# Two of the 24 output chunks of a convolution computed by three direct taps beside a minimal-filtering chunk, on eight cores

**Trace summary.** One profiled execution on the slowest core, in us unless ns is written; L12 is line 12 of the kernel. 1 busy time (PEld: TensorE's weight loads), 2 busy tenths in 40 slices (PEclk: granted clock), 3 DMA queues, 4 the chain that ended last, 5 costly groups with the idle time before them and its releaser, 6 DMA issues.

```text
span 1573.6 us, 19817 instructions; the slowest of 8 cores (1564.2 to 1573.6 us)
## 1 busy us (share of the span) xinstructions
PE 1457.1 (93%) x7088; PEld 661.0 (42%) x7088; DVE 798.2 (51%) x1377; ACT 233.9 (15%) x653; POOL 141.8 (9%) x256
## 2 busy tenths in 40 slices
PE   2678999999999999999999999469999999999996
PEld 0223444444444444444444445225444444444443
DVE  6997766667666666665254876342121121121144
ACT  0000000000000000000464654121010010010034
POOL 1001111111111111113000000000000000000000
PEclk9879999999999999999999999779999999999998
DMA  8855777767777777778977254781246246246237
GB/s 225 231 139 90 115 116 113 117 113 114 117 112 113 117 112 116 115 113 138 170 113 154 84 171 92 161 169 33 42 80 117 49 76 121 49 73 121 52 145 285
DMA packets 64673, 188.16 MB, mean 120 GB/s; under 512 B 6594, under 2 KB 6722, under 8 KB 64578
## 3 DMA queue, kind: packets, MB, share of 16 engines
q0 software_dynamic: 42448, 130.04, 51.3%
q1 hardware_dynamic: 22130, 56.85, 10.9%
HBM read 300.12 MB, written 16.78 MB: 201 GB/s over the span
## 4 chain that ended last, share of the span: by engine, by line
PE 84%; DVE 7%; DMA 6%; issue 2%; ACT 1%; ACTq 0%; SPq 0%; DVEq 0%; POOLq 0%
PE psA L286 19%; PE psB L286 19%; PE psB L448 14%; PE psA L448 14%; PE psA L407 5%; PE psA L373 4%; PE psA L385 2%; DMA bias_b<-projb 2%; DMA bias_a<-projb 2%; PE psB L428 2%; PE psA L397 2%; DMA xs<-xT 1%; DVE xt L623 1%; DVE xt L621 1%; DVE xt L622 1%
## 5 line engine op out<-in xcount | busy, mean ns | idle before, releaser
L286 PE MATMUL psA<-xt,wraw 128*128 128x512 bf16 x768 | 241.0, 392 | 61.4 <-DVE wab L635 60.0
L286 PE MATMUL psA<-xt,wab 128*128 128x512 bf16 x768 | 238.0, 393 | 0.0
L286 PE MATMUL psB<-xt,wraw 128*128 128x512 bf16 x768 | 231.7, 379 | 1.2 <-DVE wab L635 1.2
L286 PE MATMUL psB<-xt,wab 128*128 128x512 bf16 x768 | 228.4, 379 | 0.0
L448 PE MATMUL psA<-wfs,x1ta 128*128 128x512 bf16 x1024 | 228.2, 379 | 0.0
L631 DVE TENSOR_TENSOR w<-wraw 128x512 f32<-128x512 bf16 x192 | 132.6, 690 | 187.7 <-DMA wraw<-cw 183.8
L448 PE MATMUL psB<-wfs,x1tb 128*128 128x512 bf16 x1024 | 226.2, 379 | 0.0
L847 POOL DMA_DIRECT2D wraw<-cw x192 | 101.5, 529 | 627.2 <-PE psA L286 353.3
L448 PEld LDWEIGHTS psB<-wfs,x1tb 128*128 128x128 bf16 x1024 | 100.1, 98 | 120.9
L448 PEld LDWEIGHTS psA<-wfs,x1ta 128*128 128x128 bf16 x1024 | 99.7, 98 | 117.2
L286 PEld LDWEIGHTS psA<-xt,wraw 128*128 128x128 bf16 x768 | 77.3, 101 | 161.4 <-issue 77.0
(11 more groups left out here) (105 smaller groups left out, 1007.0 us busy)
## 6 DMA issues: line engine op xcount, KB each, us to landing
wraw<-cw POOLq DMA_DIRECT2D x192, 384.0 KB, 4.8
wfs<-Wp POOLq DMA_DIRECT2D x32, 1024.0 KB, 8.9
xs<-xT SPq DMA_DIRECT2D x32, 513.0 KB, 9.5
xst<-xn SPq DMA_DIRECT2D x16, 1024.0 KB, 8.1
out<-stg SPq DMA_DIRECT2D x32, 512.0 KB, 4.2
pjw<-projw POOLq DMA_DIRECT2D x8, 1024.0 KB, 46.5
wqb<-wq POOLq DMA_DIRECT2D x4, 512.0 KB, 11.6
wkb<-wk POOLq DMA_DIRECT2D x2, 1024.0 KB, 24.4
```

The lines of the kernel that those rows point to most:

```text
L286: mm = e.matmul(pbank((oc % 2) * 4 + comp), w, xt_ap(dc, comp), start=(dc == 0), stop=(dc == DC - 1))
```

**Old kernel.**

| What | Value |
|---|---|
| Busy, share of the span: TensorE, VectorE, ScalarE, GpSimd | 93%, 51%, 15%, 9% |
| First matmul starts | 26.08 us |
| First x tiles transformed from | 7.51, 11.02, 17.18, 21.32 us |
| Matmul busy in 26 to 131 us, granted clock | 72.03 us of 105, 0.82 |
| Matmul busy in 137 to 200 us, granted clock | 63.00 us of 63, 1.00 |
| VectorE busy in 26 to 131 us | 100.53 us |
| DMA engines busy in 26 to 131 us | 0.71, at 178 GB/s |
| x loads | 32 of 513 KB, 9.5 us to landing |
| Weight loads of the convolution | 192 of 384 KB; 9.2 us to landing up to 130 us, 4.8 us over the whole run |

**Reference program.**

```python
x = lax.conv_general_dilated(inputs, conv_w, window_strides=(1,), padding='SAME', dimension_numbers=('NWC', 'WIO', 'NWC')) + conv_b
q, k, v = jnp.split(x, 3, axis=-1)
...
x = _layernorm(x + attn(x), axis=-1)     # x: (4, 2048, 4096), conv_w: (3, 4096, 3072)
x = _layernorm(x + ffn(x), axis=-1)
```

**Modification.** Output chunks 1 and 2 are computed by direct taps: ScalarE copies each x tile to bf16 (8 buffers), and three taps by two halves of 512 columns are accumulated in two banks per chunk, so such a piece is 24 matmuls on weights as they were loaded, with no weight transform. They run beside chunk 0, which stays with minimal filtering, so three output chunks are made while x loads, in the order 1, 2, 0 within each group. ScalarE writes their results with the bias. The remaining 21 chunks run as before; the x slots go from 8 to 6. An x slot is now free when it is both transformed and copied. The casts, products and waits are all in the diff.

```diff
--- before.py
+++ after.py
@@ -22,7 +22,8 @@
 NT = 8
 NP = 4
 NSLOT = 4
-NXS = 8
+NXS = 6
+NXP = 8
 NU = 16
 NCH = 8
 NWS = 6
@@ -55,9 +56,13 @@
 OFF_BIASA = RING + 24576
 OFF_JUNK = OFF_BIASA + 2048
 
-PIECES = [(oc, g) for g in range(8) for oc in range(2)]
-PIECES += [(oc, g) for oc in range(2, QC) for g in range(8)]
+PIECES = [(oc, g) for g in range(8) for oc in (1, 2, 0)]
+PIECES += [(oc, g) for oc in range(3, QC) for g in range(8)]
 NPC = len(PIECES)
+PLAIN = (1, 2)
+MIN_OC = [0] + list(range(3, QC))
+W_COUNT = [sum(oc not in PLAIN for oc, g in PIECES[:p + 1])
+           for p in range(NPC)]
 
 DENSE = [("q", 0, i) for i in range(8)] + [("k", 0, i) for i in range(8)]
 DENSE += [("v", 0, i) for i in range(8)] + [("q", 1, i) for i in range(8)]
@@ -158,8 +163,10 @@
     junk = sb("junk", OFF_JUNK, (128, 512), BF16)
 
     xt = sb("xt", XT, (128, DC * 4 * TH), BF16)
-    xs = [sb(f"xs{i}", REG1 + 8192 + i * 4128, (128, T + 2), F32)
+    xs = [sb(f"xs{i}", REG1 + 6144 + i * 4128, (128, T + 2), F32)
           for i in range(NXS)]
+    xp = [sb(f"xp{i}", REG1 + 6144 + NXS * 4128 + i * 2080, (128, T + 2),
+             BF16) for i in range(NXP)]
     wraw = [sb(f"wraw{i}", RING + i * 5120, (128, 3 * NP * 128), BF16)
             for i in range(NSLOT)]
     wab = [sb(f"wab{i}", RING + i * 5120 + 3072, (128, 2 * NP * 128), BF16)
@@ -224,7 +231,7 @@
         "const_ld", "bv_ld", "wk0_ld", "wk1_ld", "wv0_ld", "wv1_ld",
         "wo0_ld", "wo1_ld", "at_ld", "xn0_ld", "xn1_ld", "bi0_ld", "bi1_ld",
         "bm0_ld", "bm1_ld",
-        "prep_v", "xt_v", "w02_v", "wab_v", "piece_t", "u2_a", "ysum_v",
+        "prep_v", "xt_v", "xp_a", "cd_a", "w02_v", "wab_v", "piece_t", "u2_a", "ysum_v",
         "conv_v", "qk_t", "qk_a", "vt_t", "vt_v", "wo_t", "wo_a", "pj_t",
         "px_v", "pj_v", "sc_t", "max_v", "exp_a", "rcp_v", "pn_v", "tp_t",
         "pte_v", "o_t", "oev_a", "sq1_a", "ln_v", "var_v", "lnv_a", "rs_a",
@@ -265,14 +272,34 @@
                                   (dc % 8) * TH + t * 128 + 128]
 
     def tensor_prog(e):
-        for p, (oc, g) in enumerate(PIECES):
-            e.wait_ge(sem["wab_v"], p + 1)
-            if p < 16:
-                if oc == 0:
-                    e.wait_ge(sem["xt_v"], 4 * NP * (g + 1))
+        def plain_piece(p, oc, g):
+            raw, b0 = wraw[p % NSLOT], 4 + 2 * (oc - 1)
+            e.wait_ge(wraw_ld[p % NSLOT], 16 * (p // NSLOT + 1))
+            for c in range(NP):
+                dc = g * NP + c
+                if oc == PLAIN[0]:
+                    e.wait_ge(sem["xp_a"], dc + 1)
+                for tap in range(3):
+                    for h in range(2):
+                        mm = e.matmul(
+                            pbank(b0 + h),
+                            raw[:, (tap * NP + c) * 128:
+                                (tap * NP + c + 1) * 128],
+                            xp[dc % NXP][:, h * TH + tap:h * TH + tap + TH],
+                            start=(dc == 0 and tap == 0),
+                            stop=(dc == DC - 1 and tap == 2))
+            mm.then_inc(sem["piece_t"], 1)
+
+        def min_piece(p, oc, g):
+            raw, ab = wraw[p % NSLOT], wab[p % NSLOT]
+            e.wait_ge(sem["wab_v"], W_COUNT[p])
+            if oc == 0:
+                e.wait_ge(sem["xt_v"], 4 * NP * (g + 1))
             elif g == 0:
-                e.wait_ge(sem["conv_v"], 2 * (oc - 1))
-            raw, ab = wraw[p % NSLOT], wab[p % NSLOT]
+                if oc == 3:
+                    e.wait_ge(sem["cd_a"], 4)
+                else:
+                    e.wait_ge(sem["conv_v"], 2 * max(oc - 3, 1))
             for c in range(NP):
                 dc = g * NP + c
                 for comp in range(4):
@@ -288,11 +315,17 @@
                                   start=(dc == 0), stop=(dc == DC - 1))
             mm.then_inc(sem["piece_t"], 1)
 
+        for p, (oc, g) in enumerate(PIECES):
+            if oc in PLAIN:
+                plain_piece(p, oc, g)
+            else:
+                min_piece(p, oc, g)
+
         def scores(u):
             b, half, t = u // 2, u // 8, (u // 2) % 4
             if u == 0:
                 e.wait_ge(sem["const_ld"], 128)
-                e.wait_ge(sem["conv_v"], 48)
+                e.wait_ge(sem["conv_v"], 44)
             else:
                 e.wait_ge(sem["exp_a"], u)
             e.wait_ge(sem["qk_a"], 16 if half == 0 else 32)
@@ -361,7 +394,7 @@
                 name, value = evac_count(G - 4)
                 e.wait_ge(sem[name], value)
             else:
-                e.wait_ge(sem["conv_v"], 46)
+                e.wait_ge(sem["conv_v"], 42)
             if kind in "qk":
                 if kind == "q":
                     e.wait_ge(wq_ld[i // 2], 16)
@@ -492,11 +525,23 @@
                         ff_lora(c, half, t)
 
     def scalar_prog(e):
+        for dc in range(DC):
+            e.wait_ge(xs_ld[dc % NXS], 16 * (dc // NXS + 1))
+            if dc >= NXP:
+                e.wait_ge(sem["piece_t"], 3 * ((dc - NXP) // NP) + 2)
+            e.activation(xp[dc % NXP][:, :], xs[dc % NXS][:, :], AF.Copy
+                         ).then_inc(sem["xp_a"], 1)
         e.wait_ge(sem["const_ld"], 128)
-        for oc in range(QC):
-            e.wait_ge(sem["piece_t"], 15 + oc if oc < 2 else 8 * oc + 8)
-            if oc >= 1:
-                e.wait_ge(sem["conv_v"], 2 * oc)
+        for oc in PLAIN:
+            e.wait_ge(sem["piece_t"], 21 + oc)
+            for h in range(2):
+                e.activation(raw_ap(oc, h), pbank(4 + 2 * (oc - 1) + h),
+                             AF.Identity, bias=convb[:, oc:oc + 1], scale=1.0
+                             ).then_inc(sem["cd_a"], 1)
+        for k, oc in enumerate(MIN_OC):
+            e.wait_ge(sem["piece_t"], 24 + 8 * k)
+            if k >= 1:
+                e.wait_ge(sem["conv_v"], 2 * k)
             e.activation(u2[:, :], pbank((oc % 2) * 4 + 1), AF.Identity,
                          bias=convb[:, oc:oc + 1], scale=0.5
                          ).then_inc(sem["u2_a"], 1)
@@ -624,51 +669,50 @@
 
         def w_transform(p):
             raw, ab = wraw[p % NSLOT], wab[p % NSLOT]
-            n = NP * 128
+            n, k = NP * 128, W_COUNT[p]
             e.wait_ge(wraw_ld[p % NSLOT], 16 * (p // NSLOT + 1))
-            if p >= 1:
-                e.wait_ge(sem["wab_v"], p)
+            if k >= 2:
+                e.wait_ge(sem["wab_v"], k - 1)
             e.tensor_add(w02[:, :], raw[:, 0:n], raw[:, 2 * n:3 * n]
                          ).then_inc(sem["w02_v"], 1)
-            e.wait_ge(sem["w02_v"], p + 1)
+            e.wait_ge(sem["w02_v"], k)
             e.tensor_add(ab[:, 0:n], w02[:, :], raw[:, n:2 * n])
             e.tensor_sub(ab[:, n:2 * n], w02[:, :], raw[:, n:2 * n]
                          ).then_inc(sem["wab_v"], 1)
 
-        def conv_evac(oc):
+        def conv_evac(k):
+            oc = MIN_OC[k]
             b0 = (oc % 2) * 4
             even = raw_t[:, oc * 1024:oc * 1024 + 1023:2]
             odd = raw_t[:, oc * 1024 + 1:oc * 1024 + 1024:2]
-            e.wait_ge(sem["u2_a"], oc + 1)
+            e.wait_ge(sem["u2_a"], k + 1)
             e.scalar_tensor_tensor(ysum[:, :], pbank(b0 + 2), 0.5, u2[:, :],
                                    op0=ALU.mult, op1=ALU.add
                                    ).then_inc(sem["ysum_v"], 1)
             e.scalar_tensor_tensor(u2[:, :], pbank(b0 + 2), -0.5, u2[:, :],
                                    op0=ALU.mult, op1=ALU.add
                                    ).then_inc(sem["ysum_v"], 1)
-            e.wait_ge(sem["ysum_v"], 2 * oc + 1)
+            e.wait_ge(sem["ysum_v"], 2 * k + 1)
             e.tensor_add(even, ysum[:, :], pbank(b0)
                          ).then_inc(sem["conv_v"], 1)
-            e.wait_ge(sem["ysum_v"], 2 * oc + 2)
+            e.wait_ge(sem["ysum_v"], 2 * k + 2)
             e.tensor_sub(odd, u2[:, :], pbank(b0 + 3)
                          ).then_inc(sem["conv_v"], 1)
 
         for p, (oc, g) in enumerate(PIECES):
-            if p < 16 and oc == 0:
+            if oc in PLAIN:
+                continue
+            if oc == 0:
                 for dc in range(g * NP, (g + 1) * NP):
                     x_transform(dc)
             w_transform(p)
-            if p == 17:
-                conv_evac(0)
-            elif p == 18:
-                conv_evac(1)
-            elif oc >= 3 and g == 1:
-                conv_evac(oc - 1)
+            if oc >= 3 and g == 1:
+                conv_evac(oc - 3)
             if p == NPC - 1:
                 e.wait_ge(sem["const_ld"], 128)
                 e.tensor_scalar_mul(bqs[:, :], bqs[:, :], 0.125
                                     ).then_inc(sem["prep_v"], 1)
-        conv_evac(QC - 1)
+        conv_evac(len(MIN_OC) - 1)
 
         def unit_max(u):
             c0 = (u % 2) * 8
@@ -895,6 +939,7 @@
         for dc in range(DC):
             if dc >= NXS:
                 e.wait_ge(sem["xt_v"], 4 * (dc - NXS + 1))
```

(1 more changed line is left out.)

**Predicted.** While x loads, TensorE was to become the bound at 13.8 us a group. 27.7 us for one chunk fewer later plus 2 us from that stage made 30 us off 1573.9, so about 1544 us, range 1537 to 1557.

**After the run.** Run time went down by 1.6%.

The changed kernel took 1549.76 us (median of four runs, 1548.65 to 1551.17) where the kernel before took 1573.89 us on the same chip: 24.1 us less, ratio 0.9842, 95% interval 0.9828 to 0.9855. The profiled execution took 1548.65 us, its slowest core (core 1) has a span of 1547.1 us, against 1573.6 us of core 3 before.

The account below looks back on a forecast made before the run.

Parts of the forecast that it names:

- the stretch behind the x loads: Convolution after x has loaded: 21 chunks left and not 22, at 3.46 us a piece, 27.7 us less.
- the stage of the x loads: From the start until x has loaded: to end at 132 us where 134.05 us stood before, 2 us less.
- VectorE as the bound before: While x loads: VectorE takes 13.83 us a group of four x tiles; one weight transform less leaves 11.6 us.
- TensorE's own time: While x loads: 64 matmuls a group take 13.8 us at full clock and become the bound; eight groups 110.6 us.
- The term that was mis-sized: DMA loads while x loads: four x tiles and three weight pieces make 13.7 us a group, level with TensorE; small stalls.
- stalls and clock together: While x loads: 3 us allowed for stalls and matmuls at the lower clock, taking the stage's end from 129 to 132 us.
- The way to the other side: While x loads: DMA held at 178 GB/s, 18.4 us a group, stage ends near 169 us, kernel about 1581 us.

**Why the prediction was nearly right, and which term was off.**

The forecast was 1544 us, with 1537 to 1557 us as its range, with a chance of 0.62 on a change within 2%. Measured were 1549.76 us, 1.6% faster. The direction and the mechanism of the gain held; the gain was 24.1 us where 30 were forecast. That it came so close is in part luck: of the 26.5 us between the two profiled executions, 22.1 us came in the convolution, for which 30 were forecast, and 4.4 us behind it, where the forecast expected nothing.

**The main cause of the gain.** The forecast took a chunk at 3.46 us a piece out of the stretch behind the x loads and expected the stage of the x loads to become 2 us shorter. One output chunk was moved out of the stage in which TensorE bounds itself and into the stage in which it stood idle about 5 us in each 13.8 us group. Behind the x loads there are 21 chunks for 22: that stretch went from 610.3 to 582.0 us on the slowest cores, 28.3 us less, against 27.7 us forecast. The added work, 48 direct matmuls a group for the 16 they replace, was taken up mostly by time that had been idle: the pauses in the groups, and the start, since the first matmul began at 13.55 us and not at 26.08 us. The stage ended only 6.2 us later (134.05 to 140.29 us).

**VectorE as the bound before.** The forecast took VectorE, with 13.83 us a group of four x tiles, for the bound while x loads, and 11.6 us with one weight transform less. This step held. TensorE had waited for the mixed weights in every group, 5.24 us in the one shown. With chunk 1 alone computed by direct taps, which takes one weight transform out of each group, the kernel took 1561.65 us against 1575.88 us, 14.2 us less, of the 17 us that eight transforms cost. On core 5, one of its earlier cores, a group then took 11.64 us; on the later ones the loads took over. The rest of the gain came with the second chunk.

**TensorE's own time.** A group of 64 matmuls took 13.86 us where nothing held it, 13.8 us forecast. The taps' shifted views of the copy cost nothing that the trace shows: 48 matmuls in 10.41 us are 0.217 us each, and 16 of minimal filtering in 3.45 us are 0.216 us each.

**The term that was mis-sized: the loads.** The forecast put a group's loads at 13.7 us, level with TensorE, from the mean time that the two queues take for their bytes over the whole span (240 GB/s for such a group), and allowed 3 us for stalls and clock together; the stage was to end at 132 us. A group moves four x tiles of 513 KB and three pieces of 384 KB, 3.28 MB. On four cores that rate was there: 236 to 239 GB/s, 13.8 us a group, and the stage ended at 129.8 to 131.3 us; TensorE was busy 86.7 to 88.6 us of the 90 between 20 and 110 us there, so that is also the rate at which TensorE itself asks. On the other four, one of each pair (0,1), (2,3), (4,5), (6,7), it was 217 to 219 GB/s, so 15.0 us a group, and the stage ended at 138.0 to 140.3 us. The metric is the slowest core, and its stage ended 8.3 us behind the forecast.

On core 1, the slowest, TensorE lost 10.0 us in five pauses behind its first matmul (4.09, 1.45, 1.55, 0.53 and 2.37 us). An estimated 5.1 us more went in two stretches, one at the start and one after the longest pause, 48 matmuls in 13.18 us and 30 in 8.83 us where the full clock gives 10.41 and 6.51. The granted clock of this core was 0.96 as a mean between 20 and 110 us, so it ran part of that time at the lower of its two levels, 1.2 and 2.4 GHz, after it had stood idle; on core 0, whose longest pause behind the start was 0.74 us, it was 1.00.

**What shows that it is the rate of the loads.** Three changes of the same kernel tell it apart. With the eight small constant loads moved behind the x loads, the first pause fell from 4.09 to 1.40 us, but the waits for the copy still summed to 8.1 us for 8.5, and the late cores finished the stage at 137.5 to 140.5 us as before. With two more x slots on top of that, an x load took 27.0 us from issue to landing and not 19.9, the late cores had 217 to 219 GB/s, where with the late constants alone they had 217 to 221, and the kernel took 1550.36 us: not the number of slots. With the weight loads of chunks 1 and 2 cut to one tap of three (those chunks then use wrong weights for the other two), the slowest core's waits for the copy were gone (at most 2.4 us on any core, where the late cores had 5.9 to 9.0 us), its x loads landed in 9.0 us, all cores got 209 to 214 GB/s, and the late cores finished at 129.2 to 134.4 us.

In each pair one core got more and the other less: 239 and 217, 238 and 218, 239 and 219, 236 and 218 GB/s. The Trainium skill, page HBM Reference, section Specifications (TRN2), says that the two cores of such a pair share one memory domain of about 716 GB/s; the trace agrees with the sharing, in that the late cores come one to a pair, but it shows no ceiling. Weights are read as f32 and written as bf16 (with the lighter weight loads 3.41 MB less were written and 6.82 MB less were read from memory), so a group reads 4356 KB for 3204 KB written; by that the pair of cores 0 and 1 read an estimated 456 x 1.36 = 620 GB/s, below the page's figure. The DMA engines were not full on the late cores either: busy 0.85 to 0.87 of the window, against 0.91 to 0.95 on the others. So the runs show that the rate of the loads held the late cores, but not what holds that rate, nor why the shares are unequal.

**What the forecast left out.** It had nothing changing behind the convolution. From the query projection to the feed-forward product the slowest cores went from 324.5 to 319.6 us. Over the eight cores the mean went from 321.5 to 318.0 us. It was 318.9 us with the constants behind the x loads, 316.6 us with two more x slots on top, 321.5 us again with the lighter weight loads, and 320.6 us with one direct chunk. In the changed kernel paired cores enter that stage 9 to 10 us apart, with late constants and with more x slots 5 to 13 us; in the kernel before and with lighter loads it is 3 to 8 us, but with one direct chunk also 6 to 9 us. That they disturb one another less when out of step would fit this, but is only argued, and the 4.9 us stay unexplained. With the lighter loads the late cores finished the stage about 6 to 9 us earlier and the kernel gained about 4 to 5 us, so part of an earlier end was lost again behind it; that this is the same behaviour is not shown either.

**The way to the other side.** The forecast named a group of 18.4 us at the mean 178 GB/s of the old stage, ending at 1581 us. That rate was no limit: it was a mean over 26 to 131 us, and the last x load was issued at 93.1 us. The kernel before moved 227 GB/s from 26 to 93 us and 92 GB/s from there to 131 us on its slowest core. The changed kernel moved 217 to 239 GB/s.

**What to carry to other kernels.**

Idle time of TensorE under another engine's bound can be filled with more matmuls that need less of that engine, and the gain is read in the stage from which the work was taken (28.3 us here), less what the fuller stage grows by (6.2 us). Before filling it, count bytes per group as well as engine time, and leave room for a core that gets less than the rate worked out from the whole span (217 for 240 GB/s here): where loads and TensorE are level, a tenth less is the whole margin. Where loads land later when more are in flight (27.0 us for 19.9 here), more buffers do not help, and fewer bytes do.

**What the runs showed of the hardware that was not expected.**

The loads of a pair of cores came out unequal: 236 to 239 against 217 to 219 GB/s in all four pairs, 7 to 10 us at the end of a 130 us stage. Which core of a pair is the later one changes: core 6 was the later of its pair in the changed kernel and core 7 with the late constants. At lower demand, with the lighter weight loads, the shares were even (209 to 214 GB/s). The first matmul waited for the first weight piece until 13.55 us, although the first x tile had landed at 5.1 us.
